# Low halves of two experts' weights: from VectorE to GpSimd, by way of weights scaled in place on ScalarE

## What was changed

VectorE no longer makes the low halves of experts 0 and 1. After each high half of these two experts ScalarE scales the same f32 piece of `staged` in place by 256, and GpSimd subtracts the high half from it. GpSimd does all five subtractions of an expert in one go: for expert 0 in iteration 1 behind `hidden_low(q, 2)`, for expert 1 in iteration 3 behind `attention_low(b2, 0)`. The late experts are split as before.

```diff
--- before.py
+++ after.py
@@ -228,7 +228,7 @@
             st2_ready halves2_ready parts2_ready mv2_ready ve2_ready rs2_ready nb2_ready xn2_ready t2_done h2T_ready h2h_ready h2l_ready
             rt_done lmax_ready lsh_ready pexp_ready rsum_ready prec_ready rp_ready before_ready ties_ready
             tied_ready joined_ready weighed_ready cum_ready w_ready
-            gu_in dn_in wgu_h wgu_l wdn_h wdn_l gu_done th_ready sg_ready hf_ready hidh_ready hidl_ready
+            gu_in dn_in wgu_s wdn_s wgu_h wgu_l wdn_h wdn_l gu_done th_ready sg_ready hf_ready hidh_ready hidl_ready
             y_done acc_ready gb_in fin_mul fin_add out_done
             gue_done the_ready sge_ready hfe_ready hideh_ready hidel_ready ye_done first_ready x1f_in last_in last_mul last_add""".split()
         s = {n: sem(n) for n in names}
@@ -493,6 +493,16 @@
                     pool.tensor_tensor(ties[:, :, :, :], before[:, :, :, :], rp[:, :, :].unsqueeze(2).to_broadcast([P, TT, E, E]),
                                        ALU.mult).then_inc(s["weighed_ready"], 1)
 
+            def split_low(e):
+
+                for j in range(IJ):
+                    pool.wait_ge(s["wgu_s"], IJ * e + j + 1)
+                    pool.tensor_tensor(gu_l[:, e, j, :].rearrange("p (g m) -> p g m", g=2 * KD), staged_gu[:, :, j * P:(j + 1) * P],
+                                       gu_h[:, e, j, :].rearrange("p (g m) -> p g m", g=2 * KD), ALU.subtract).then_inc(s["wgu_l"], 1)
+                pool.wait_ge(s["wdn_s"], e + 1)
+                pool.tensor_tensor(dn_l[:, e, :, :].rearrange("p j d -> p (j d)"), staged_dn,
+                                   dn_h[:, e, :, :].rearrange("p j d -> p (j d)"), ALU.subtract).then_inc(s["wdn_l"], 1)
+
             def iteration(q):
                 ahead, b2, b3 = q.at(1), q.at(-2), q.at(-3)
 
@@ -518,7 +528,11 @@
                     pool.tensor_tensor(kl[:, :, :], k32[:, :, :], kh[:, q.par, :, :], ALU.subtract).then_inc(s["kl_ready"], 1)
 
                 hidden_low(q, 2)
+                if first_time(q, 1):
+                    split_low(0)
                 attention_low(b2, 0)
+                if first_time(q, 3):
+                    split_low(1)
 
                 hidden_low(q, 3)
                 divided(b2, 1)
@@ -639,6 +653,15 @@
                 if j == 0:
                     act.wait_ge(s["gu_in"], 32 * (e + 1))
                 split_gu(e, j)
+                act.wait_ge(s["wgu_h"], IJ * e + j + 1)
+                piece = staged_gu[:, :, j * P:(j + 1) * P]
+                act.activation(piece, piece, ACT.Copy, scale=WS).then_inc(s["wgu_s"], 1)
+
+            def split_early_dn(e):
+
+                split_dn(e, e)
+                act.wait_ge(s["wdn_h"], e + 1)
+                act.activation(staged_dn, staged_dn, ACT.Copy, scale=WS).then_inc(s["wdn_s"], 1)
 
             def attention_high(b, half):
 
@@ -697,7 +720,7 @@
                     act.wait_ge(s["ye_done"], TT * (EARLY * (B - 1) + 1))
                     split_dn(0, EARLY)
                 if first_time(q, 3):
-                    split_dn(1, 1)
+                    split_early_dn(1)
 
                 exponentials(q, 2)
                 hidden_high(q, 1)
@@ -725,7 +748,7 @@
                 if first_time(q, 0):
                     for j in range(IJ):
                         split_piece(0, j)
-                    split_dn(0, 0)
+                    split_early_dn(0)
                 if first_time(q, 1):
                     split_output_weights()
 
@@ -1011,8 +1034,6 @@
                 maxima(q, 0)
                 gated_piece(q, 0)
                 turned(b2, 0)
-                if first_time(q, 3):
-                    split_gu(1, IJ + 1, 0)
 
                 maxima(q, 1)
                 if ahead.real:
@@ -1025,8 +1046,6 @@
                 if first_time(q, 0):
                     modulation(1)
                     gates()
-                if first_time(q, 3):
-                    split_gu(1, IJ + 2, 1)
 
                 maxima(q, 2)
                 if q.real:
@@ -1036,8 +1055,6 @@
                         dve.tensor_scalar(qe[:, q.par, odd, :, :], qh[:, :, :], mask[:, odd:odd + 1], None, ALU.mult).then_inc(s["qe_ready"], 1)
                 route(route_logits)
                 gated_piece(q, 2)
-                if first_time(q, 3):
-                    split_gu(1, IJ + 3, 2)
 
                 if b1.real:
 
@@ -1047,27 +1064,17 @@
                 maxima(q, 3)
                 turned_back(b2, q, 0)
                 gated_piece(q, 3)
-                if first_time(q, 1):
-                    split_gu(0, 1, 0)
-                if first_time(q, 3):
-                    split_gu(1, IJ + 4, 3)
 
                 maxima(q, 4)
                 route(route_sum)
                 turned(b2, 1)
                 route(route_probabilities, route_order)
                 gated_piece(q, 4)
-                if first_time(q, 1):
-                    split_gu(0, 2, 1)
-                if first_time(q, 3):
-                    split_dn(1, 1)
 
                 turned_back(b2, q, 1)
                 maxima(q, 5)
                 second_share(b4)
                 gated_piece(q, 5)
-                if first_time(q, 1):
-                    split_gu(0, 3, 2)
 
                 if b2.real:
 
@@ -1082,8 +1089,6 @@
                 route(route_cumulate)
                 gated_piece(q, 6)
                 route(route_weights)
-                if first_time(q, 1):
-                    split_gu(0, 4, 3)
                 if first_time(q, B + 2):
                     first_late(0)
 
```

## The program it belongs to

```python
h = _layernorm(x, axis=-1) * (1 + ca) + sa
x = x + ga * _L0_attn_ref(h, L0_attn_w_qkv, L0_attn_b_qkv, L0_attn_w_o, L0_attn_b_o)
h = _layernorm(x, axis=-1) * (1 + cb) + sb
x = x + gb * _L0_ffn_ref(h, L0_ffn_router_w, L0_ffn_gate_w, L0_ffn_up_w, L0_ffn_down_w)
...
for e in range(n_exp):
    g = jax.nn.silu(x @ gate_w[e].T)
    u = x @ up_w[e].T
    y = g * u @ down_w[e].T
    out = out + y * w[:, e:e + 1]
```

## Where the time went without the edit

| what | value |
|---|---|
| time, median of 3 runs | 1381.17 us (1381.05 to 1383.09) |
| time of the profiled execution | 1383.68 us |
| its span in the profile | 1382.0 us |
| TensorE matmul busy | 1304.9 us (94%) |
| VectorE busy | 940.6 us (68%) |
| ScalarE busy | 626.0 us (45%) |
| GpSimd busy | 338.3 us (24%) |
| chain that ended last, by engine | PE 78%, DVE 11%, issue 5%, ACT 2%, POOL 1%, DMA 1% |
| TensorE, VectorE, ScalarE, GpSimd busy in 49 to 67 us | 15.16, 13.14, 10.44, 2.12 us of 18 |
| the same in 67 to 90 us | 17.05, 15.50, 15.78, 9.83 us of 23 |
| the same in 90 to 127 us | 33.04, 28.34, 26.01, 19.50 us of 37 |
| granted TensorE clock in these three | 0.77, 0.81, 0.98 of full speed |

### Its profile

One profiled execution on the slowest core, in us unless ns is written; L12 is line 12 of the kernel. 1 busy time (PEld: TensorE's weight loads), 2 busy tenths in 40 slices (PEclk: granted clock), 3 DMA queues, 4 the chain that ended last, 5 costly groups with the idle time before them and its releaser, 6 DMA issues.

```text
span 1382.0 us, 28458 instructions
## 1 busy us (share of the span) xinstructions
PE 1304.9 (94%) x10124; PEld 831.7 (60%) x10124; DVE 940.6 (68%) x1781; ACT 626.0 (45%) x1180; POOL 338.3 (24%) x465
## 2 busy tenths in 40 slices
PE   5779999999999999879999999999999999999997
PEld 3346666666666666665666565565666656665655
DVE  4777777777777776556666666766766676666677
ACT  3576666666666665542333333332333233333321
POOL 3245555555555554440000000000000000000322
PEclk8789999999999999999999999999999999999999
DMA  6332222222222232001000100100010002000223
GB/s 193 107 96 67 67 66 67 63 61 64 65 65 65 58 104 52 13 9 47 0 0 1 46 0 0 46 0 0 0 46 0 0 5 86 0 0 0 76 92 91
DMA packets 81529, 62.70 MB, mean 45 GB/s; under 512 B 7072, under 2 KB 75584, under 8 KB 81472
## 3 DMA queue, kind: packets, MB, share of 16 engines
q1 hardware_dynamic: 81472, 61.95, 16.3%
HBM read 44.99 MB, written 16.81 MB: 45 GB/s over the span
## 4 chain that ended last, share of the span: by engine, by line
PE 78%; DVE 11%; issue 5%; ACT 2%; POOL 1%; DMA 1%; SPq 0%; DVEq 0%; ACTq 0%; POOLq 0%
PE bank L1188 70%; DVE mx L974 3%; PE bank L1271 2%; PE bank L1238 2%; PE bank L1254 2%; DVE th_e L948 1%; PE bank L1281 1%; DVE hf_e L953 1%; DVE tq L984 1%; DVE acc L963 1%; DVE bn L891 1%; DMA qst<-nm 1%; ACT q L709 1%; ACT th_e L609 1%; DVE parts L899 0%
## 5 line engine op out<-in xcount | busy, mean ns | idle before, releaser
L1188 PE MATMUL bank<-h2h,gu_h 128*128 (+2 forms) x1280 | 431.5, 337 | 15.4 <-DVE hf_e L953 15.2
L1188 PE MATMUL bank<-h2h,gu_l 128*128 (+2 forms) x1280 | 430.6, 336 | 0.0
L1188 PE MATMUL bank<-h2l,gu_h 128*128 (+2 forms) x1280 | 430.5, 336 | 0.0
L1188 PE MATMUL bank<-dn_h,qst 128*128 128x256 f16 x768 | 209.3, 273 | 0.9 <-issue 0.9
L1188 PE MATMUL bank<-dn_h,kst 128*128 128x256 f16 x768 | 209.3, 273 | 0.0
L1188 PE MATMUL bank<-dn_l,qst 128*128 128x256 f16 x768 | 209.3, 273 | 0.0
L1120 DVE SCALAR_TENSOR_TENSOR prob<-prob,bank 128x512 f32<-128x512 f32 x192 | 131.3, 684 | 111.4 <-ACT prob L795 111.4
L795 ACT ACTIVATE prob<-bank 128x512 f32<-128x512 f32 x192 | 113.5, 591 | 199.0 <-PE bank L1188 198.6
L1188 PEld LDWEIGHTS bank<-h2h,gu_h 128*128 128x128 f16 x1280 | 124.9, 98 | 128.6 <-issue 38.3
L558 POOL TENSOR_TENSOR vx<-acc,at 128x512 f32<-128x512 f32 x14 | 17.9, 1312 | 720.1 <-DVE acc L1111 720.1
L974 DVE TENSOR_REDUCE mx<-bank 128x4 f32<-128x1024 f32 x128 | 155.9, 1218 | 43.7 <-PE bank L1238 42.9
(11 more groups left out here) (143 smaller groups left out, 2049.2 us busy)
## 6 DMA issues: line engine op xcount, KB each, us to landing
qst<-q_scratch SPq DMA_DIRECT2D x96, 64.0 KB, 3.0
kst<-k_scratch SPq DMA_DIRECT2D x96, 64.0 KB, 3.1
xa<-in_x SPq DMA_DIRECT2D x16, 256.0 KB, 2.9
staged<-in_gate_t SPq DMA_DIRECT2D x8, 512.0 KB, 3.8
staged<-in_up_t SPq DMA_DIRECT2D x8, 512.0 KB, 4.7
staged<-in_down_t SPq DMA_DIRECT2D x8, 512.0 KB, 5.7
xr<-in_x SPq DMA_DIRECT2D x16, 256.0 KB, 2.7
residual<-xr SPq DMA_DIRECT2D x16, 256.0 KB, 2.2
```

Of the source, the lines that this page charges most:

```text
L1188: mm = pe.matmul(dst, w, a, start=(i == 0), stop=(i == len(terms) - 1))
```

## Timing with the edit

New time over old: 1.0058, so slower.

The changed kernel takes 1391.13 us (median of 4 runs, 1390.48 to 1391.46); the kernel before, timed with it, takes 1381.76 us (median of 4, 1381.05 to 1383.09). The ratio is 1.0058, with a 95% interval of 1.0046 to 1.0070, so the change costs 8.0 us (6.4 to 9.7). Costs in this text are worked out from the ratios; in the experiments the medians give costs within 0.6 us of them. The two profiled executions took 1383.68 us before and 1391.19 us after, and their spans are 7.2 us apart.

The account below looks back on a forecast made before the run. The prediction took TensorE (94% busy) to bound the kernel, so only moved TensorE waits in iterations 1 to 3 count. Its terms, -0.5 + 0.6 + 0.3 + 0.5 + 2.4 = +3.3 us, gave 1384.5 us, range 1381.3 to 1388.5.

Parts of the forecast that it names:

- stands ahead of hid_el and at: Iteration 3, GpSimd: the 6.9 us block delays at's end from 106.3 to near 110.6, so VectorE's transpose comes 2.4 us late.
- the output projection, which began just when al was done, stalls TensorE by as much: Iteration 3: al follows the late transpose of at, so TensorE stalls ahead of the output projection, +2.4 us.
- the 2.20 us: Iteration 1: duration of expert 0's dn_l on VectorE, the only removed split on the chain; 0.5 us counted saved.
- a lower clock: After a stall: TensorE's granted clock may drop for some microseconds, lengthening only the upper side; no size in the sum.
- 0.6 + 0.3 + 0.5 us: ScalarE's passes: 0.6 ahead of ah and 0.3 ahead of the last exponential in iteration 2, 0.5 through th_e in iteration 3.
- The three waits of TensorE that it named: Output projection waiting for ah and last exponential, iteration 2 (0.6, 0.3 us); maxima's transfer behind th_e, iteration 3 (0.5 us).
- 1.1 less 0.6: Iteration 3: ScalarE's pass behind dn_h pushes th_e and the maxima's transfer 1.1 us; removed gu_l gives back 0.6.
- The saving in iteration 1: Expert 0's dn_l leaves VectorE's chain; projections and exponentials hold the same point behind it, so 0.5 us saved.
- the other side: Rival: block's delay absorbed, earlier chain start and expert 1 load win 2 us or more; about 1380 us; faster: chance 0.07.
- Later iterations give nothing back: After iteration 3: TensorE is nearly full, so later iterations recover none of the +3.3 us.

## Looking back

### Why the prediction was wrong

It said 1384.5 us (1381.3 to 1388.5), slower with a chance of 0.57. The kernel took 1391.13 us, above that range. The direction was right; the size, 8.0 us against 3.3, was not.

**Main cause.** Most of the loss comes from GpSimd's block of five subtractions (6.7 us) in iteration 3. With GpSimd making only the first expert's low halves, in iteration 1, the kernel took 1381.91 us against 1383.02; with only the second expert's, in iteration 3, it took 1391.38 us, the whole loss. With ScalarE's scaling passes for both experts but the subtractions left on VectorE it took 1384.85 us, so the passes are the smaller part. While the block runs, small VectorE operations that read two operands from SBUF are held: three of them took 3.88 us in place of 1.11 us. TensorE waits for the operation behind them, 4.08 us in place of 1.31 us, its granted clock falls to half, and the next 24 matmuls take 4.87 us in place of 2.69 us. With TensorE kept busy in that wait by repeated matmuls, the clock stayed up and the kernel took 1387.05 us, 4.0 us over the kernel before in place of 8.0; in its trace, 2.0 us of the gain are made in iteration 3, and the changed kernel's loss of clock at the passage to stage two (below) is absent.

**The step that failed.** The forecast said that the block "stands ahead of hid_el and at", so that al comes 2.4 us late and "the output projection, which began just when al was done, stalls TensorE by as much". It followed GpSimd's queue and took VectorE to run at its own pace beside it. It did not: VectorE's router operations were held by the block, and the gate-up piece that hangs on them comes ahead of the output projection on TensorE. The first stall was therefore elsewhere and cost 2.77 us. The trace of the kernel before had the sign: dn_l of the first expert took 2.20 us beside hl on GpSimd, and dn_l of the second expert, of the same size, took 1.22 us. The forecast used the 2.20 us as a size and did not ask what had stretched it. The stall that it did describe exists: with the operations that the gate-up piece needs (the gated piece) moved ahead of the held ones on VectorE, the output projection waited 2.47 us for al, as forecast, and the kernel took 1388.70 us. In the changed kernel it is hidden behind the other one.

**The clock.** The forecast named a lower clock and gave it only the upper side. It cost 2.2 us in iteration 3, nearly as much as the stall that was counted (2.4 us). This follows from the failed step: where the forecast's stall was the longest one left, 2.47 us, the clock stayed at 1.00; it fell in the wait of 4.08 us, which the forecast did not see.

**ScalarE's passes.** Priced at 0.6 + 0.3 + 0.5 us. With these passes alone, and the subtractions on VectorE, the kernel took 1384.85 us against 1383.02, 2.3 us (1.0 to 3.7), of which the trace shows 1.0 us in iteration 3 and 1.2 us of clock at the passage. The three waits of TensorE that it named are all there in the changed kernel. In iteration 2 the wait ahead of the output projection grew by 0.32 us (0.6 was priced), and the one for the exponentials by 0.66 us, of which the next wait gave back 0.54 us (0.3 was priced). In iteration 3 TensorE waited 0.63 us ahead of the maxima's transfer and 0.21 us more ahead of the next gate-up piece, and 0.60 us came back with VectorE's removed split (1.1 less 0.6 was priced). In sum that is 0.7 us of waits where 1.4 us were priced. The mechanism held, and its size was within what was priced; what the passes cost beyond that, when alone, was the clock at the passage.

**The saving in iteration 1**, 0.5 us for dn_l off VectorE: with only that half of the change the ratio was 0.9992 (0.9982 to 1.0001). It is small or nothing, as said. The load of the second expert, with which the forecast argued for the other side, was issued 3.1 us earlier in that kernel, and nothing was won that shows.

**"Later iterations give nothing back"** held: the delay was 4.10 us at the end of iteration 3 and 4.17 us at the last store of stage one, 14 sequences later. But more was lost. At the passage to stage two the changed kernel lost another 3.1 us, all of it TensorE at half clock over the same work and the same idle times. The kernel before, with 3.9 us of repeated matmuls put into iteration 3 and nothing else, also lost 1.7 us there in its trace (and 1.1 us to a transfer whose issue took longer), and took 5.8 us more (4.1 to 7.3) than without them. So this loss can come without GpSimd's block or a stall. The amount does not follow the shift: traces that came to the passage 0.6, 1.6, 2.2, 2.5, 4.0 and 4.2 us behind lost 1.2, 2.9, 0.0, 1.7, 1.6 and 3.1 us there. The forecast put this term at nothing; what sets its size, and why all four runs of the changed kernel had a high total (1390.48 to 1391.46), is open.

A budget of the profiled execution, each step the difference of two marks in both traces: 0.4 us in iteration 3 ahead of the stall, 2.8 us stall, 2.2 us clock behind it, 3.1 us clock at the passage, 0.1 us in between, less 1.25 us by which it was ahead at the start of iteration 3 (0.7 us of that already at the first weight load): 7.2 us at the end.

### What to carry to other kernels

Work moved from VectorE to an idle GpSimd is not free for VectorE: list the VectorE operations with two SBUF inputs that fall into the new GpSimd stretch, and take each as lasting until the GpSimd instruction beside it ends; what hangs on them in TensorE's order is the price. Here one block of 6.7 us beside such operations, with GpSimd's own results wanted soon, cost most of the 8 us, and the same block beside maxima read from PSUM, with nothing waiting for it, cost nothing that shows. Where a wait of TensorE grows long, ask what the work behind it costs at half clock (2.2 us here behind 4.08 us, nothing behind 2.47 us), and hold a total that is compared within 0.3% to be uncertain by a few us of clock elsewhere: 18 runs of the kernel before reached from 1380.99 to 1385.97 us.

### What the runs showed of the hardware

**VectorE held by GpSimd.** A VectorE comparison of 128x128 with both inputs in SBUF took 0.29 us alone and 1.20 us beside GpSimd's subtractions, the next 0.71 and 2.20 us; each ended about 0.15 us after a GpSimd instruction did. In the kernel before, a gu_l split on VectorE took 1.06 us in place of 0.68 us beside GpSimd's al. The other way round, in the kernel before, dn_l on VectorE (107.16 to 108.38 us) took its usual 1.22 us, and GpSimd's hid_el, begun inside it at 107.77 us, took 1.14 us and not 0.67. In the profile the hold is part of VectorE's busy time, not of its idle time. An operation with one input in PSUM was not held: th_e took 0.41 us at 108.31 us, inside GpSimd's hid_el (108.20 to 108.91 us). Nor was one with a single input in SBUF: the reciprocal rec took 0.26 us at 104.38 us, inside the block, and 0.25 us before. Neither were maxima read from PSUM, beside the block of iteration 1 in the changed kernel (GpSimd's timeline, then VectorE's):

```profile
46.72 4.48 POOL L500 TENSOR_TENSOR gu_l<-staged,gu_h 128x512 f16<-128x512 f32 x4
```

```profile
50.10 1.23 DVE L997 TENSOR_REDUCE mx<-bank 128x4 f32<-128x1024 f32 x1 [2.42 <-PE bank L1241]
```

The Trainium skill, page "SBUF — State Buffer", section "SBUF: two separate sides", states that VectorE and GpSimd share one pair of ports, which one of them holds for a whole instruction while the other blocks, and that VectorE operations with two SBUF inputs are among those that need it when the GpSimd instruction reads SBUF. The traces agree, with the durations above.

**The clock.** It fell to 0.50 in a 4.08 us wait and stayed full when the wait was filled with matmuls; in the kernel with the gated piece moved forward it stayed full behind a 2.47 us wait. But of two waits of 1.79 and 1.78 us, before the same work and after the same work, one (in the changed kernel) was followed by half clock for 3.4 us and the other (in the kernel before) was not. Executions of one kernel spread as well: the kernel before with repeated matmuls put in took 1386.51 to 1390.63 us. Its two fastest runs had a mean granted clock of 0.986, its two slowest 0.983, so the spread goes with the clock; no two executions of one kernel were traced to show where. The Trainium skill, page "TensorE: Matmul & The Clock Gate", section "What's actually happening", states that the throttled clock is the default and activity releases it, and that the monitor runs free of the kernel, so that the point of change varies. The difference between those two waits agrees with it; no run here varied by itself the time at which a wait fell.
